# A 64-wide mixture of experts at the end of a fused network: first products in pairs on the array's row halves, the sum over experts in one reduction

## The edit

It does these things in the last stage:

- The normalised tokens are written twice side by side, so that their transpose has 128 rows, the same 64 features twice. The first weights of even experts lie on rows 0 to 63, those of odd ones on rows 64 to 127. A pair of first products uses one half of the rows each, and writes to two banks.
- The four pairs of block c+1 each stand ahead of the second products of one tile of block c. The second products of a tile go through all eight experts into one bank of 512 columns, on top of a product of three rows of ones with the second biases (cut into three bf16 parts).
- VectorE multiplies such a bank by the tile's eight weights in one instruction, and sums over the experts with `h` as a ninth summand in a second one. The steps that choose the next block's experts stand between these instructions. The transposes of the weights and the products for their biases are gone.
- The three bf16 parts of the biases are made by nine dependent VectorE steps at the start of `experts_stage`.

```diff
+             (S.w1_1[0:D, :, :], A["w1_1"].rearrange("(q a) d h -> a d q h", a=2)[0]),
+             (S.w1_1[D:128, :, :], A["w1_1"].rearrange("(q a) d h -> a d q h", a=2)[1]), ...
+             ... (S.b2_row[:, :], A["b2_1"].rearrange("e d -> (e d)").partition_broadcast(3))]
...
@@ experts_stage, vector
+            def split_b2(eng):
+                split.start(eng)
+                do = split.do
+                do(V.tensor_copy(b2_part[:, 0, :], S.b2_row[:, :]))
+                do(V.tensor_tensor(b2_rest[:, 0, :], S.b2_row[:, :], b2_part[:, 0, :], ALU.subtract))
+                do(V.tensor_copy(b2_part[:, 1, :], b2_rest[:, 0, :]))
+                do(V.tensor_tensor(b2_rest[:, 1, :], b2_rest[:, 0, :], b2_part[:, 1, :], ALU.subtract))
+                do(V.tensor_copy(b2_part[:, 2, :], b2_rest[:, 1, :]))
+                do(V.tensor_scalar(b2_rest[:, 0, :], b2_part[:, 0, :], S.ident[0:3, 0:1], None, ALU.mult))
+                for k in (1, 2):
+                    do(V.scalar_tensor_tensor(b2_rest[:, 0, :], b2_part[:, k, :], S.ident[0:3, k:k + 1], b2_rest[:, 0, :],
+                                              ALU.mult, ALU.add))
+                do(V.tensor_copy(S.b2_3[:, :], b2_rest[:, 0, :]))
...
             V.memset(xsT[D:D + 1, :, :], 1.0).then_inc(padded, 1)
+            split_b2(dve)
             dve.wait_ge(S.experts_in, 64)
             experts = owners(dve, 0, 2 * CH)
             for r in range(2):
                 copy_w2(experts, r)
...
@@ second_experts_stage, vector
+            def multiply(c, r, k):
+                dve.wait_ge(y_ready, c * CH + k + 1)
+                V.tensor_tensor(parts[:, r, k, :, 0:E1].rearrange("p d e -> p e d"), y_bank(k).rearrange("p (e d) -> p e d", d=D),
+                                bc(share[:, r, k, :].unsqueeze(2), [128, E1, D]), ALU.mult).then_inc(weighed, 1)
+
+            def total(c, r, k):
+                if k == 0:
+                    dve.wait_ge(h_put, c + 1)
+                    if c >= 2:
+                        dve.wait_ge(sent[r], 16 * (c // 2))
+                dve.wait_ge(weighed, c * CH + k + 1)
+                V.reduce_sum(acc[:, r, k, :], parts[:, r, k, :, :], AX.X).then_inc(summed, 1)
...
@@ second_experts_stage, tensor
+            def router(c, r):
...
+                for k in range(0, CH, 2):
+                    for a in range(2):
+                        rows = slice(D * a, D * a + D)
+                        last = M(score_bank[a][:, E1 * (k // 2):E1 * (k // 2) + E1], xT[rows, r, T * (k + a):T * (k + a) + T],
+                                 S.wr1[rows, :], start=True, stop=True)
+                last.then_inc(scored, 1)
+
+            def up(c, r, p):
+                pe.wait_ge(x_copied, c + 1)
+                if c * NP2 + p >= 2:
+                    pe.wait_ge(gelued, 2 * (c * NP2 + p - 1))
+                for a in range(2):
+                    rows = slice(D * a, D * a + D)
+                    last = M(up_bank(p, a)[:, :], S.w1_1[rows, p, :], xT[rows, r, :], start=True, stop=True)
+                last.then_inc(hidden, 1)
+
+            def down(c, r, k):
+                pe.wait_ge(gelued, (c + 1) * E1)
+                if c * CH + k >= 2:
+                    pe.wait_ge(weighed, c * CH + k - 1)
+                M(y_bank(k)[:, :], S.ones_bf[0:3, :], S.b2_3[:, :], start=True, stop=False)
+                for e in range(E1):
+                    last = M(y_bank(k)[:, D * e:D * e + D], hid[:, r, e, T * k:T * k + T], S.w2_1[:, e, :],
+                             start=False, stop=(e == E1 - 1))
+                last.then_inc(y_ready, 1)
+
+            turn_x(0, 0)
+            for p in range(NP2):
+                up(0, 0, p)
+            router(0, 0)
+            turn_x(1, 1)
+            for c in range(NCH):
+                r = c % 2
+                after = c + 1 < NCH
                 for k in range(CH):
+                    if after:
+                        up(c + 1, 1 - r, k)
+                    if after and k == 0:
+                        router(c + 1, 1 - r)
+                    down(c, r, k)
+                    if c + 2 < NCH and k == 1:
+                        turn_x(c + 2, r)
```

More of the change, by code:

```diff
@@ L1389, in experts_stage @@
         ys = sb("ys", [128, 2, CH, D])
+        b2_part = sb("b2_part", [3, 3, E1 * D], BF16)
+        b2_rest = sb("b2_rest", [3, 2, E1 * D])
         loaded = [sem(f"slots_loaded{r}") for r in range(2)]
@@ L1401, in experts_stage @@
         y_copied = sem("y_copied")
+        split = Steps(S, sem("b2_split_steps"))
         rows_in = A["slot_x"].rearrange("(g k p) d -> g p k d", k=CH, p=128)
@@ L1878, in second_experts_stage @@
 def second_experts_stage(nc, S, A, out):
+    NP2 = E1 // 2
     with ExitStack() as ctx:
@@ L1885, in second_experts_stage @@
         r2 = sb("r2", [128, B])
-        xr = sb("x4", [128, 2, CH, D])
+        xr = sb("x4", [128, 2, CH, 2, D])
         xT = sb("x4T", [128, 2, W])
@@ L1891, in second_experts_stage @@
         top_f = sb("top_f1", [128, CH, 2])
-        gates = sb("gates1", [128, 2, CH])
+        gap = sb("gap1", [128, CH])
         hot = sb("hot1", [128, 2, CH, E1])
         share = sb("share", [128, 2, CH, E1])
-        shareT = sb("shareT", [E1, W])
-        hid = sb("hid1", [HID, 4, W])
+        hid = sb("hid1", [HID, 2, E1, W])
+        parts = sb("parts", [128, 2, CH, D, E1 + 1])
         acc = sb("acc", [128, 2, CH, D])
-        zeroed = sem("x4T_zeroed")
         scaled = sem("r2_rooted")
+        x_made = sem("x4_made")
         turned = sem("x4_turned")
@@ L1903, in second_experts_stage @@
         scored = sem("router1_scored")
[L1904 to L1907, removed]
+        logits_read = sem("logits1_read")
+        differed = sem("tops_differed")
+        tanhed = sem("gap_tanhed")
         hidden = sem("hidden1")
@@ L1910, in second_experts_stage @@
         y_ready = sem("y1_ready")
+        weighed = sem("y1_weighed")
+        summed = sem("y1_summed")
+        h_put = sem("h_put")
         sent = [sem(f"sent{r}") for r in range(2)]
[L1912 to L1916, removed]
+        dve_st = Steps(S, sem("experts1_dve_steps"))
         block = ctx.enter_context(nc.Block())
+        up_bank = lambda p, a: S.ps[2 * (p % 2) + a]
+        y_bank = lambda k: S.ps[4 + k % 2]
+        x_bank = S.ps[6]
+        score_bank = [S.ps[7], S.ps[6]]
         @block.vector
@@ L1922, in _ @@
             V = nc.vector
+            st = dve_st
+            st.start(dve)
             def normed(c, r, reused):
-                x_st.start(dve, c)
-                tiles = bass.ds(c * CH, CH)
                 if reused:
                     dve.wait_ge(turned, c - 1)
-                x_st.do(V.tensor_tensor(xr[:, r, :, :], S.h[:, tiles, :], bc(S.mean[:, tiles].unsqueeze(2), [128, CH, D]),
-                                        ALU.subtract))
-                x_st.do(V.tensor_tensor(xr[:, r, :, :], xr[:, r, :, :], bc(r2[:, tiles].unsqueeze(2), [128, CH, D]), ALU.mult))
@@ L1932, in normed @@
[L1932 to L1938, removed]
-                dve.wait_ge(scored, c + 1)
-                st.do(V.tensor_tensor(logits[:, :, :], S.ps[3][:, 0:CH * E1].rearrange("p (k e) -> p k e", e=E1),
-                                      bc(S.br1[:, :].unsqueeze(1), [128, CH, E1]), ALU.add))
+                for k in range(CH):
+                    t = c * CH + k
+                    last = V.tensor_scalar(xr[:, r, k, :, :], bc(S.h[:, t, :].unsqueeze(1), [128, 2, D]), S.mean[:, t:t + 1],
+                                           r2[:, t:t + 1], ALU.subtract, ALU.mult)
@@ L1942, in choose, with logit, best @@
+                last.then_inc(x_made, 1)
+            def logit(c):
+                dve.wait_ge(scored, c + 1)
+                for a in range(2):
+                    V.tensor_tensor(logits[:, :, :].rearrange("p (k a) e -> p a k e", a=2)[:, a],
+                                    score_bank[a][:, 0:2 * E1].rearrange("p (k e) -> p k e", e=E1),
+                                    bc(S.br1[:, :].unsqueeze(1), [128, 2, E1]), ALU.add).then_inc(logits_read, 1)
+            def best():
                 for k in range(CH):
@@ L1943, in choose, with where @@
                     st.done(V.max(top[:, k, :], logits[:, k, :]))
-                st.wait()
+            def where():
                 for k in range(CH):
                     st.done(V.max_index(top_i[:, k, :], top[:, k, :], logits[:, k, :]))
[L1947 to L1950, removed]
+                V.tensor_tensor(gap[:, :], top[:, :, 1], top[:, :, 0], ALU.subtract).then_inc(differed, 1)
@@ L1951, in choose, with mark_best, mark_hot @@
+            def mark_best():
+                st.done(V.tensor_copy(top_f[:, :, :], top_i[:, :, 0:2]))
+            def mark_hot():
                 for j in range(2):
@@ L1953, in choose @@
                                             bc(top_f[:, :, j:j + 1], [128, CH, E1]), ALU.is_equal))
[L1954 to L1960, removed]
-                dve.wait_ge(tanhed, c + 1)
```

(209 more changed lines are left out.)

8 lines of the change are left out of this document (4 added, 4 removed).

## The computation

```python
def _L1_ffn_ref(x, gamma, beta, Wr, br, W1, b1, W2, b2):      # E = 8, K = 2, D = 64, H = 128
    mu = jnp.mean(x, axis=-1, keepdims=True)
    var = jnp.mean(jnp.square(x - mu), axis=-1, keepdims=True)
    xn = (x - mu) * jax.lax.rsqrt(var + EPS) * gamma + beta
    logits = jnp.einsum('bsd,de->bse', xn, Wr) + br
    top_vals, top_idx = jax.lax.top_k(logits, K)
    w = jax.nn.softmax(top_vals, axis=-1)
    w_full = jnp.einsum('bsk,bske->bse', w, jax.nn.one_hot(top_idx, E, dtype=w.dtype))
    y = jnp.zeros(x.shape[:-1] + (DOUT,), x.dtype)
    for e in range(E):
        h = jax.nn.gelu(jnp.einsum('bsd,dh->bsh', xn, W1[e]) + b1[e], approximate=False)
        y_e = jnp.einsum('bsh,hd->bsd', h, W2[e]) + b2[e]
        y = y + y_e * w_full[..., e, None]
    return y
...
h = h + _L1_ffn_ref(_layernorm(h, axis=-1), ...)
```

## Baseline

| | |
|---|---|
| median of three runs | 887.86 us |
| the profiled execution's own time | 888.22 us |
| its span in the trace | 885.2 us |
| mean granted clock of TensorE | 0.779 |
| busy: TensorE / VectorE / ScalarE | 552.8 / 502.5 / 231.2 us |
| last stage, 735 to 885 us: first products, second products | 128 and 512 instructions, busy 69.1 and 63.1 us |
| experts stage: VectorE's first copies of second weights / first second products start at | 469.67 us / 476.58 us |
| last stage: additions into `acc` / gelus | 55.0 us (x256) / 43.8 us (x64) |

### Profiler output for the unedited kernel

One profiled execution on the slowest core, in us unless ns is written; L12 is line 12 of the kernel. 1 busy time (PEld: TensorE's weight loads), 2 busy tenths in 40 slices (PEclk: granted clock), 3 DMA queues, 4 the chain that ended last, 5 costly groups with the idle time before them and its releaser, 6 DMA issues. The chain is left out here.

```text
span 885.2 us, 12279 instructions
## 1 busy us (share of the span) xinstructions
PE 552.8 (62%) x4080; PEld 402.8 (46%) x4080; DVE 502.5 (57%) x1726; ACT 231.2 (26%) x386; POOL 263.3 (30%) x371
## 2 busy tenths in 40 slices
PE   0786899600069847327007996243766756999998
PEld 0465456300057635026007996022434444777776
DVE  5786222389936669873004553154878753665564
ACT  0221121490011111001002432121543432443343
POOL 1111000186634210077753442636552000000000
PEclk9999999855578955555557998556887866999999
DMA  4160000000000063000003553101100000000000
GB/s 149 36 222 0 1 1 1 0 0 0 0 1 1 1 115 78 2 24 26 26 19 78 115 121 74 19 13 22 20 16 11 1 1 0 7 8 12 7 7 12
DMA packets 57413, 27.61 MB, mean 31 GB/s; under 512 B 47591, under 2 KB 54471, under 8 KB 56583
## 3 DMA queue, kind: packets, MB, share of 16 engines
q1 hardware_dynamic: 36360, 18.45, 8.4%
q10 hardware_dynamic: 16896, 4.20, 2.1%
q0 software_dynamic: 4096, 4.20, 1.9%
HBM read 15.29 MB, written 11.54 MB: 30 GB/s over the span
## 5 line engine op out<-in xcount | busy, mean ns | idle before, releaser
L1978 DVE SCALAR_TENSOR_TENSOR acc<-banks,share,acc 128x64 f32<-128x64 f32 x256 | 55.0, 277 | 47.0 <-PE banks L2062 44.9
L1305 POOL DMA_INDIRECT slot_x<-xn,slot_u x64 | 63.8, 997 | 41.1 <-DVE before L1255 21.9
L2062 PEld LDWEIGHTS banks<-w,hid 128*128 128x128 f32 x512 | 65.3, 192 | 23.1 <-issue 22.5
L1701 POOL DMA_INDIRECT yg<-slot_y,slot_u x64 | 62.1, 970 | 30.0 <-issue 18.2
L2053 PE MATMUL banks<-x4T,w 128*128 128x512 f32 x128 | 69.1, 635 | 0.0
L2062 PE MATMUL banks<-w,hid 128*128 128x64 f32 x512 | 63.1, 269 | 0.0
L2114 ACT ACTIVATE hid<-banks,b 128x512 f32<-128x512 f32 x64 | 43.8, 686 | 72.7 <-PE banks L2053 72.7
L1031 PE MATMUL banks<-ident,qk_rows 128*128 128x128 f32 x64 | 10.1, 310 | 76.5 <-POOL qk_rows L1003 76.5
L1429 PE MATMUL banks<-ident,xs 128*64 128x128 f32 x128 | 18.3, 289 | 48.3 <-DVE xsT L1514 48.2
L1527 POOL COPY w1e<-w 65x128 f32 x128 | 31.3, 290 | 52.8 <-PE banks L1438 39.5
L641 DVE TENSOR_TENSOR proj<-banks,proj_b 128x1300 f32<-128x1300 f32 x8 | 12.1, 1511 | 57.5 <-PE banks L689 57.5
(11 more groups left out here) (368 smaller groups left out, 1324.1 us busy)
## 6 DMA issues: line engine op xcount, KB each, us to landing
slot_x<-zeros SPq DMA_DIRECT2D x4, 1024.0 KB, 8.2
xs<-slot_x SPq DMA_DIRECT2D x32, 128.0 KB, 2.3
slot_y<-ys ACTq DMA_DIRECT2D x32, 128.0 KB, 2.0
x_bc<-in_x SPq DMA_DIRECT2D x1, 2048.0 KB
w<-in_w SPq DMA_DIRECT2D x1, 2048.0 KB
idx_bc<-idx_scratch SPq DMA_DIRECT2D x1, 1024.0 KB, 4.7
slot_x<-xn,slot_u POOLq DMA_INDIRECT x64, 2.1
yg<-slot_y,slot_u POOLq DMA_INDIRECT x64, 2.5
```

What stands on the lines that cost most here:

```text
L1305: nc.gpsimd.indirect_dma_start(A["slot_x"], bass.IndirectOffsetOnAxis(ap=S.slot_u[:, c, b:b + 1], axis=0), S.xn[:, b, :], None).then_inc(s ...
L1701: nc.gpsimd.indirect_dma_start(yg[:, j, b, :], None, A["slot_y"], bass.IndirectOffsetOnAxis(ap=S.slot_u[:, j, b:b + 1], axis=0)).then_inc( ...
L1978: add_st.done(V.scalar_tensor_tensor(acc[:, r, k, :], S.ps[4 + e % 4][:, D * k:D * k + D], share[:, r, k, e:e + 1], acc[:, r, k, :], ALU.m ...
L2062: last = M(S.ps[4 + e % 4][:, D * k:D * k + D], hid[:, e % 4, T * k:T * k + T], S.w2_1[:, e, :], start=True, stop=True)
```

## A guess before measuring

TensorE was taken to set the last stage's pace at clock 1.0, so its terms count in full: 29 us saved in eight blocks less 10.5 us given back is 18.5 us, so 869.5 us, range 860 to 879.

## Timing with the edit

Run time stayed within half a per cent, down by 0.39%.

| | before | after |
|---|---|---|
| median | 889.00 us (20 runs, 886.01 to 890.84) | 885.45 us (20 runs; all but one 882.81 to 889.45) |
| ratio to before | 1 | 0.9961, 95% interval 0.9948 to 0.9974 |
| the profiled execution: time, span | 888.22, 885.2 us | 882.81, 881.1 us |
| last stage, from ScalarE's first table load to the end of the span | 149.7 us (from 735.46) | 147.7 us (from 733.36) |
| second products, first products (on row halves after), busy | 63.1 us, 69.1 us | 76.3 us, 43.7 us |

The change makes the program 0.4% faster; 869.5 us (860 to 879) was forecast. The busy time of the first products fell by 25.4 us, but that of the second products rose by 13.2 us with the same 512 instructions. Of the 4.1 us by which the two spans differ, 2.1 us lie ahead of the last stage, where executions of one kernel differ by as much, and only 2.0 us in it.

The account below looks back on a forecast made before the run.

Parts of the forecast that it names:

- the start of the stage: Last stage, first block: eight gelus (0.69 us each) stand before any second product, giving back about 4 us with a lower clock.
- The overlap of the row halves: Last stage, first products: two row halves overlap, so a pair takes 1.15 us instead of 1.84, saving 2.8 us a block.
- The block of four tiles: Last stage, TensorE: a block of 17 us saves net 3.6 us, times 8 = 29 us.
- The bias row: Last stage, TensorE: four added bias rows of 512 columns a block, 0.25 us each, 1.0 us.
- What was given back: Losses set against the 29 us saved: first block, longer last step, bias steps and waits between tiles, 10.5 us.
- VectorE's steps that cut the biases: Ahead of the experts stage's first copies: nine dependent VectorE steps, about 6 us, of which some 4 us show.
- Multiply and sum: Last stage, VectorE: 0.7 us each, 5.6 us a block replacing 6.9 us of additions; longer last step gives back 0.5 us.
- The waits between tiles: Last stage: waits between tiles give back 2 us.
- The rival: Last stage: halves do not overlap between 128-row products; a block saves only 0.8 us, time 892 us; slower given 0.03.

## Looking back

### Why the prediction was wrong

**The outcome.** The forecast was 869.5 us with a range of 860 to 879 us, and 885.45 us was measured. The main cause is TensorE's granted clock: in the last stage it fell from 1.0 to 0.50 near 751 us and stayed there for some 37 us, with the engine busy all the while. With that fall prevented, by two products without use in the 2.1 us in which TensorE idled, the kernel took 866.87 us, 18.6 us less; by the ratios to the kernel before on the same chip, 0.9961 and 0.9766, it is 17 us. Two such products just behind the idle time gave 870.63 us, and two pairs on row halves inside it 868.96 us. In all three the clock stayed at 1.0 until the last block.

These are VectorE's sums of the first tile of the first and of the third block, in the changed kernel and then in the one with the idle time filled:

```profile
754.99 0.74 DVE L2005 TENSOR_REDUCE acc<-parts 128x64 f32<-128x576 f32 x1
799.24 0.73 DVE L2005 TENSOR_REDUCE acc<-parts 128x64 f32<-128x576 f32 x1
...
754.46 0.74 DVE L2005 TENSOR_REDUCE acc<-parts 128x64 f32<-128x576 f32 x1
783.07 0.73 DVE L2005 TENSOR_REDUCE acc<-parts 128x64 f32<-128x576 f32 x1
```

The changed kernel needed 799.24 - 754.99 = 44.25 us between them, the filled one 783.07 - 754.46 = 28.61 us: 15.6 of the 16.7 us by which their last stages differ lie there. The other executions fit: 18 of the changed kernel had a mean clock of 0.748 to 0.758, against 0.769 to 0.775 in the filled kernel's four. The profiled one of the changed kernel had 0.717, since its clock was low from 22 to 110 us too (0.59, 1.00 before); it was the fastest of the 19 all the same.

**The step that failed.** The prediction gave the start of the stage "about 4 us with a lower clock". It saw that the first block's eight gelus would stand before any second product, but put the clock's part inside these 4 us without a reason, and did not ask how long a low clock could last in the new mix of work. The clock alone cost 16.7 us there. The kernel before gave no warning of it: its clock rose near 746 us and stayed at 1.0 over an idle time of 0.68 us, as its timeline of TensorE shows:

```profile
750.60 1.10 PE L2047 MATMUL banks<-b,shareT 8*128 8x64 f32 x8 [0.68 <-ACT shareT L2106]
```

**What made the fall long.** A fall after idle time is not new: in the kernel before, with the idle time in its first block made longer (1.54 us instead of 0.68), the clock also fell to 0.50, but was back after some 3.4 us and the kernel took 892.03 us, 4.5 us more than the kernel before beside it. In the changed kernel with its first products over all 128 rows, and each of them in turn with eight narrow instructions, the clock fell and was back within 4 us (891.71 us). With both 128-row products in front of the 16 narrow instructions it did not fall, behind the same 2.12 us of idle time and the same work ahead of it (893.11 us). So the idle time alone is not the cause; with the same wait, the work right behind it made the difference, in one trace of each kernel. What the idle time itself adds is not shown, since no run took it away without adding work. Whether the row halves by themselves or only together with the 16 narrow instructions in a row kept the clock low for 37 us is open: row halves in turn with shorter rows of narrow work were not run. Why it rose at 788 us is open too.

The Trainium skill, page "TensorE: Matmul & The Clock Gate", Part 1, tells of two states, 1.2 and 2.4 GHz, the low one for an idle and the high one for a busy engine. The two levels agree with this trace (0.50 and 1.00). That busy work releases the clock does not carry over as it stands: from 760 to 788 us TensorE was busy for 28.00 us at 0.50, and there the measurement decides.

**The overlap of the row halves: right.** A pair of first products on row halves was put at 1.15 us instead of 1.84 us; it takes 1.06 us at clock 1.0. With the row halves alone undone a tile takes 4.02 us instead of 3.31 us, and the kernel 893.11 us, 26 us more than the 866.87 us of the filled kernel, in which the clock held too. Of these, 0.7 us a tile make 23 us in 32 tiles. Without the row halves the change is 0.6% slower than before. The Trainium skill, page "TensorEngine Tiling (Array Packing)", section Theoretical Speedup, gives up to 2x for a contraction of 64 or less; the trace has 1.84/1.06 = 1.7.

**The block of four tiles: right in kind, too large.** 3.6 us saved in a block was forecast; it went from 17.13 to 14.30 us (start of the same VectorE step in one block and the next, at clock 1.0), so 2.8 us, 22.6 us in eight such blocks instead of 29. The difference sits in the second products, whose time was taken over from the old order at 0.84 us for eight instructions: in the new order 16 of them take 1.93 us and not 1.68, 1.0 us a block. Ahead of 128-row products they take 1.83 us (756.66 to 758.49 us), so 0.1 us of it goes with the next work being on row halves. The bias row took 0.32 us, forecast 0.25, 0.3 us a block; the pairs, 0.09 us better each, make up for that.

**What was given back, apart from the clock at the start: too large.** VectorE's steps that cut the biases took 5.2 us, forecast 6. They put off the first second products of the experts stage by 1.6 us instead of 4 (11.56 instead of 9.95 us after the last zeroing of that stage), and nothing of it is left at the last stage, which begins 268.6 us after that zeroing, before 268.8 us. Multiply and sum were put at 0.7 us each and took 1.07 and 0.75 us: 7.3 us a block, more than the 6.9 us of additions that they replace, and not 5.6 us. That premise was wrong and did no harm but at the last tile, as VectorE is busy for 50.63 of the 76 us from 792 to 868 us. The waits between tiles, forecast at 2 us, came to 0.33 us in these 76 us. At the very end a second fall of the clock took 3.2 us in the filled kernel and 3.1 us in the changed one; it was not forecast. In the filled kernel the last two tiles, which take 2.24 us each at clock 1.0, took 3.53 and 4.20 us; the fall came some 8 us after the last pair of first products, with no idle time between. In all, the filled kernel's last stage is 149.7 - 131.0 = 18.7 us shorter than before's, near the 18.5 us of the forecast's sum. That is luck: 6.4 us less were saved than forecast (22.6 and not 29), and 6.6 us less given back (3.9 and not 10.5).

**The rival was another one.** The slower case named was that the halves do not overlap, 892 us. They do, at 1.06 us a pair. That case was priced about right, as the kernel with the halves undone took 893.11 us; the risk lay in the clock.

### What to carry to other kernels

When a change makes TensorE's work thinner or moves a wait near the start of a stage, read the granted clock in short windows around that place: behind 2 us of idle time, 37 us at half clock cost 17 us here, and the engine showed as fully busy. If the clock falls there, try a few products without use next to the wait before judging the change; two of 0.9 us turned a gain of 0.4% into one of 2.3%.

### What the runs showed of the hardware

- The clock can stay at 0.50 for 37 us with TensorE busy without a break, in a mix of pairs on row halves (2.0 us), bias rows (0.5 us) and 16 narrow instructions (3.5 us); at the start of the stage it had risen during 16 half-row instructions back to back (738.5 to 744 us).
- The same mix also ran at 1.0 for 76 us (792 to 868 us), and in the three kernels with added products from 758 to 850 us. It ran at either level; the rise at 788 us came without a change in the mix.
- In second products and bias rows alone, without first products between them, the clock fell some 8 us after the last pair of the stage, with no idle time.
- A multiply of 128 x 512 from the banks into a layout with a stride of nine elements took 1.07 us; the gelu of 512 columns from a bank took 0.68 us.
